# A two-layer decoder: cross scores computed transposed, four score banks, a new order for every engine, and filler matmuls

## The chip, the cores and the metric

The kernel runs on all 8 cores of one Trainium2 chip; each core computes two of the 16 sequences and shares nothing with the others. The time is device microseconds of the slowest core.

## What is computed

Six stages, each followed by a residual sum and a layer norm over 256 features; 128 tokens a sequence.

```
x = LN(x + self_attention(x))         # 16 heads of 16, causal
x = LN(x + cross_attention(x, ctx))   # 32 heads of 8, axial rotary on q and k
x = LN(x + lora_moe_ffn(x))           # 256 -> 1024 -> 256, top 2 of 8 experts
x = LN(x + latent_attention(x))       # 16 heads, latent of 64, causal, rotary
x = LN(x + cross_attention(x, ctx))
x = LN(x + bit_ffn(x))                # ternary weights, 8-bit activations

# the cross attention
q = rope((x @ Wq).reshape(b, n, 32, 8), pos); k, v = split(ctx @ Wkv); k = rope(k, ctx_pos)
w = softmax(einsum('bqhd,bkhd->bhqk', q, k) / sqrt(8))
y = einsum('bhqk,bkhd->bqhd', w, v).reshape(b, n, 256) @ Wout + bout
```

## The kernel before

Each stage is a `Phase`, a unit is one sequence of one phase, so there are 12 units. For every engine the kernel builds a table of steps by name and phase, and `walk` calls them in the order of one string, `SCHEDULE`: a line for each unit, in which `>name` belongs to the next unit and `<name` to the one before. The same string orders all engines; each engine only skips the steps it has no part in. A semaphore for each kind of result orders the engines among themselves.

In a cross unit: `kx` (keys projected, PE), rotated by DVE (L1010, L1016) and POOL (L1345), `kT` (transposed, PE, copied by ACT), POOL's `kT_step` (L1359) that spreads the keys into `kdiag` with a mask for each head, 4 heads in 512 columns; `v`; `xT`, `q`, `qT` the same for the queries. Then for each of 8 groups of 4 heads: `S` (L555, one matmul of 64 rows and 512 columns into `s_bank[g % 2]`, in fp32 two instructions), `R` (L1058, row maximum on DVE), `M` (L1066, maximum subtracted into `shifted`), `X` (L841, exp on ACT), `PT` (L564, four transposes into two banks, L850 two copies on ACT), `PV` (L588, four matmuls into 32-row strips of `pv_bank`; a column of ones in `v_cross` gives the denominator), a copy by ACT (L858), `PO` (L595, transposed back), and on DVE the reciprocal and the product (L1101, L1103). `oT` transposes the result once more, and `y` projects it. Then `y` on DVE adds the residual (`z`, L1115), `stats`, `var`, POOL's power (L1374) and `xn` (L1130) normalise.

`S(g)` waits for `M(g-2)`. The self and the latent phase run through the same steps, with a causal mask added by a matmul (L546). `prep0` to `prep5` (L646, L651) multiply weights of the latent phase between cross steps; they need three raw weights that share memory with `lora_w1` and the raw bit weights, so SP loads `lora_w1` after two of them and the bit weights (`BIT_RAW`, L405) after all six. `wabs0` to `wabs2` (L879) on ACT sum the absolute bit weights, `wsum` adds them up on PE and scales on DVE, `ternary0` to `ternary8` round them on DVE.

Two lines of the schedule:

```python
START = ("warm0 xT warm1 qk qkT angles v S0 S1 R0 M0 sines >xT X0 R1 M1 >qk")
    "X1 PT0 <PO3 S2 S3 <oT0 R2 >kx M2 PV0 <y <stats X2 <var <xn PT1 >kT R3 >v M3 >xT PO0 PV1 X3 PT2 >q PO1 PV2 PT3 "
    "PO2 PV3 >qT PO3 >S0 >S1 >R0 >M0 oT0 >X0 >R1 y stats >M1",
```

## Time and profile before

| | |
|---|---|
| median of 3 runs | 258.09 us (257.82 to 263.32) |
| the profiled execution | 257.71 us; span of its slowest core, 6, 255.6 us |
| spans of the cores | 251.2 to 255.6 us |
| mean granted clock of PE | 0.940 to 0.965 of 2.4 GHz |
| busy share in the span | PE 84%, DVE 68%, PE loads 57%, ACT 47%, POOL 27% |
| instructions | 4323 |
| loaded from memory | 16.9 MB, most of it in the first 50 us |

The profile is of core 6. The span counts from its first to its last instruction; 2.1 us of the execution lie around it.

### The profile page before, as it was taken

Reading aid. Unit: us, or ns where it says so; the run is one execution under the profiler, and the core shown is the slowest. Engines: PE = TensorE matmul, PEld = TensorE weight load, DVE = VectorE, ACT = ScalarE, POOL = GpSimd, SP = SyncE. Lnnn points to the kernel's source line nnn. Section 1 sums busy time; section 2 is a strip of 40 time slices with the busy share of each in tenths; the row PEclk is TensorE's granted clock in tenths of the full one; section 3 lists DMA queues with packets and bytes.
Section 4 is the critical chain, followed back from the end, with each engine's and each line's share of the span. In section 5 each row is a group of like instructions: output and inputs, shape, how many; then the busy total and the mean of one; then the engine's idle time right before and its main releaser. Section 6 shows DMA issues by size and latency. Waiting matters only on the chain.

```text
span 255.6 us, 4323 instructions; the slowest of 8 cores (251.2 to 255.6 us)
## 1 busy us (share of the span) xinstructions
PE 215.6 (84%) x1448; PEld 145.3 (57%) x1448; DVE 174.2 (68%) x450; ACT 120.5 (47%) x289; POOL 68.4 (27%) x91
## 2 busy tenths in 40 slices
...
PEclk9999997999999999999999999999999979979555
...
GB/s 97 185 188 320 329 277 319 95 0 0 3 164 0 4 67 268 162 0 3 0 1 4 0 0 3 0 3 0 0 0 190 0 0 3 0 0 3 1 0 41
DMA packets 9365, 17.43 MB, mean 68 GB/s; under 512 B 4256, under 2 KB 6560, under 8 KB 8320
## 3 DMA queue, kind: packets, MB, share of 16 engines
...
## 4 chain that ended last, share of the span: by engine, by line
PE 53%; DVE 23%; issue 9%; ACT 6%; POOL 5%; DMA 3%; SPq 0%; POOLq 0%; DVEq 0%; ACTq 0%
PE bank L555 10%; PE bank L564 7%; PE bank L588 6%; DVE row_max L1058 3%; PE bank L728 3%; PE bank L520 3%; PE bank L524 3%; DVE shifted L1066 3%; DMA w_self<-in_self_qkv 3%; PE bank L633 2%; PE bank L693 2%; POOL kdiag L1359 2%; PE bank L463 2%; DVE xs L1130 2%; PE bank L583 2%
## 5 line engine op out<-in xcount | busy, mean ns | idle before, releaser
L1058 DVE TENSOR_REDUCE row_max<-bank 128x4 f32<-128x512 f32 x48 | 32.8, 684 | 12.0 <-PE bank L555 10.6
L841 ACT ACTIVATE probs<-shifted 128x512 f32<-128x512 f32 x48 | 30.3, 632 | 20.1 <-DVE shifted L1066 19.4
L1066 DVE TENSOR_TENSOR shifted<-bank,row_max 128x512 f32<-128x512 f32 x48 | 33.2, 691 | 4.2
L850 ACT COPY probsT<-bank 128x256 f32<-128x256 f32 x96 | 30.7, 370 | 5.4 <-PE bank L564 5.0
L564 PE MATMUL bank<-ident,probs 128*128 128x128 f32 x192 | 32.5, 294 | 0.0
L555 PE MATMUL bank<-kdiag,qkT 64*128 64x512 f32 x80 | 30.8, 640 | 0.8 <-DVE shifted L1066 0.6
L1374 POOL TENSOR_TENSOR rs<-var,minus_half 128x1 f32<-128x1 f32 x12 | 6.6, 548 | 88.5 <-DVE var L1126 88.5
L564 PEld LDWEIGHTS bank<-ident,probs 128*128 128x128 f32 x192 | 22.1, 148 | 9.1 <-issue 7.1
L858 ACT COPY ov_sb<-bank 128x128 f32<-128x128 f32 x40 | 10.6, 265 | 25.3 <-PE bank L588 24.6
L588 PE MATMUL bank<-probsT,v_cross 128*32 128x128 f32 x256 | 17.0, 300 | 5.9 <-ACT probsT L850 5.1
L1359 POOL TENSOR_TENSOR kdiag<-qkT,cross_mask 128x512 f32<-128x512 f32 x16 | 17.2, 1106 | 3.2 <-ACT qkT L809 3.2
L1101 DVE RECIPROCAL rec<-bank 128x4 f32<-128x4 f32 x48 | 8.5, 176 | 13.7 <-PE bank L595 12.6
L588 PEld LDWEIGHTS bank<-probsT,v_cross 128*32 128x32 f32 x256 | 7.6, 112 | 13.1 <-issue 7.0
L1391 POOL TENSOR_TENSOR kdiag<-kdiag 128x512 f32<-128x512 f32 x8 | 10.6, 1324 | 14.4 <-DVE kdiag L1053 7.3
L555 PEld LDWEIGHTS bank<-kdiag,qkT 64*128 64x128 f32 x80 | 8.6, 184 | 8.1 <-issue 4.6
L1103 DVE TENSOR_TENSOR o_sb<-bank,rec 128x32 f32<-128x32 f32 (+2 forms) x48 | 11.3, 235 | 1.7
L595 PE MATMUL bank<-ident,ov_sb 128*128 128x128 f32 x40 | 12.2, 305 | 0.0
L1345 POOL TENSOR_TENSOR qk<-rot_a,rot_b 128x256 f32<-128x256 f32 x4 | 3.8, 952 | 25.3 <-DVE rot_b L1016 25.3
L595 PEld LDWEIGHTS bank<-ident,ov_sb 128*128 128x128 f32 x40 | 5.9, 148 | 7.6 <-issue 6.1
L1130 DVE TENSOR_SCALAR xs<-z,mv,rs 128x256 f32<-128x256 f32 x12 | 7.0, 586 | 4.6 <-POOL rs L1374 4.6
L520 PE MATMUL bank<-qcT,w_cat 128*128 128x128 f32 x64 | 8.8, 281 | 1.4 <-issue 0.9
L693 PE MATMUL bank<-xT,w_lora_w 128*128 128x128 f32 x64 | 9.8, 275 | 0.0
...
## 6 DMA issues: line engine op xcount, KB each, us to landing
...
raw<-in_lat_kv SPq DMA_DIRECT2D x1, 1024.0 KB, 9.6
w_lora_w<-in_lat_q SPq DMA_DIRECT2D x1, 1024.0 KB, 12.4
w_lora_w<-in_lora_w SPq DMA_DIRECT2D x1, 1024.0 KB, 5.8
raw<-in_bit_gate SPq DMA_DIRECT2D x1, 1024.0 KB, 6.9
raw<-in_bit_val SPq DMA_DIRECT2D x1, 1024.0 KB, 12.3
raw<-in_bit_out SPq DMA_DIRECT2D x1, 1024.0 KB, 14.3
```

What stands on the lines that cost most here:

```text
L520: mm = pe.matmul(front[:, j * T:(j + 1) * T], w_cat[:, HG * g + j, 0:128], qcT[:, s, :], start=True, stop=True)
L555: mm = pe.matmul(sbank[:, :], qkT[rows, s, g * 2 // ph.groups, :], keys.rearrange("p h t -> p (h t)"), start=not ph.causal, stop=True)
L564: mm = pe.transpose(pT_bank[j // 2][:, j % 2 * T:(j % 2 + 1) * T], probs[:, g % 2, j, :], ident[:, :])
L588: mm = pe.matmul(pv_bank[g % 2][OVW * j:OVW * (j + 1), 0:T], v[:, s, h * step:h * step + OVW], probsT[:, g % 2, j, :], start=True, stop=True)
L595: pe.transpose(pv_bank[g % 2][:, T:2 * T], ov_sb[:, g % 2, :], ident[:, :]).then_inc(sem["po_ps"], 1)
L693: pe.matmul(bank[q][:, f * T:(f + 1) * T], w["lora_w1"][:, c, cols], xT[:, s, c, :], start=(f == 0 and c == 0), stop=False, skip_group_che ...
L841: nc.scalar.activation(probs[:, g % 2, :, :], shifted[:, g % 2, :, :], ACT.Exp, scale=float(ph.scale)).then_inc(sem["p_exp"], 1)
L850: nc.scalar.copy(probsT[:, g % 2, 2 * j:2 * j + 2, :].rearrange("p h t -> p (h t)"), pT_bank[j][:, 0:2 * T]).then_inc(sem["pT_sb"], 1)
L1058: V.tensor_reduce(row_max[:, g % 2, :], s_bank[g % 2][:, :].rearrange("p (h t) -> p h t", h=HG), AX_X, ALU.max).then_inc(sem["row_max"], 1)
L1066: V.tensor_tensor(shifted[:, g % 2, :, :], s_bank[g % 2][:, :].rearrange("p (h t) -> p h t", h=HG), bc(row_max[:, g % 2, :], 2, T), ALU.su ...
L1130: V.tensor_scalar(xs[:, (ph.index + 1) % 2, s, :], z[:, s, :], mv[:, s, 0:1], rs[:, s, :], ALU.subtract, ALU.mult).then_inc(sem["xn_ready" ...
L1359: P.tensor_tensor(kdiag[:, s, HG * g:HG * (g + 1), :], bc(qkT[:, s, 2 + chunk, :], 1, HG), bc(mask, 2, T), ALU.mult).then_inc(sem["k_diag" ...
```

## The change

Cross phases. `self` and cross columns of the weights are laid out anew, so that heads fall into row strips of 32. Queries and keys are kept with gaps: `qx` and `kx` hold each number beside a second one. For the keys the second is 1, for the queries 0, and DVE writes the negated row maxima of the scores into the gaps of the queries. The scores are computed twice: once as before, only to take the maxima (`S_quad`: 4 matmuls of 32 rows and 512 columns into banks 0 to 3, two quads a unit), then transposed, keys in the partitions, from operands that carry 1 and the maximum (`C`: `kTx` and `qdiag`, 64 rows, 512 columns, two groups a step). ACT takes the exponential from the bank straight into `probsT` (`X_cross`). `PV` sums four groups in one accumulation over padded values (`v_pad`) and once more over padded ones for the denominators; `N` on DVE takes one reciprocal of 128x128 and one product for 16 heads, straight into `oT`. The steps `M`, `PT`, `PO`, `oT` and the copies by ACT are gone from the cross phases. New are `kE` (four transposes and a copy), `E` (two transposes, a copy, two masks of 512 columns on POOL, twice a unit), two memsets on POOL.

Self and latent. Each score group has a bank of its own (`s_bank` is banks 0 to 3), and `PT` transposes back into the same bank, with one copy of 512 columns. In self all four groups are computed in one step `S`.

All. Four strings, one for an engine, take the place of `SCHEDULE`. `fill` steps on PE, three matmuls of 128 columns with ones, stand in the lines of cross 1 and bit; the second warm-up grows from 5 to 9 matmuls. The weights of cross 1 share memory with those of cross 0 and are loaded after cross 0's last `y`. `y` of cross 0 waits for preps 2 and 6.

```diff
+ORDER = {
+    "PE": [
+        "warm0 warm1 xT qk qkT v S0 >xT >qk PT0 PT1 >qkT PV0 PV1 >v PO0 PO1 PT2 PT3 PV2 PV3 PO2 >S0 PO3 oT0 y",
+        "PT0 PT1 PV0 PV1 PT2 PO0 PO1 PT3 PV2 PV3 PO2 PO3 oT0 y",
+        "prep0 prep1 kx kT kE v xT q qT >kx S0 >kT >kE E0 >v S1 >xT >q C0 C1 E1 PV0 PV1 PV2 PV3 C2 C3 PV4 PV5 "
+        ">qT PV6 PV7 >S0 y >S1 >E0 prep2",
+        ">xT C0 >ru0 C1 PV0 PV1 E1 PV2 PV3 prep3 C2 C3 PV4 PV5 prep4 PV6 PV7 prep5 >zT y",
+        "H0 spread H1 D0 >xT D1 >ru0 A Y >zT y",
+        "wsum spread H0 >xT H1 >down D0 D1 >cT >Q0 >Q1 >S0 >Q2 >S1 >Q3 >S2 A >PT0 Y y",
+        "PV0 S3 PT1 PT2 >xT PV1 >down PV2 PT3 PV3 >cT >Q0 >Q1 >S0 >Q2 >S1 >Q3 >S2 >>kx oT0 >S3 oT1 >>kT >PT0 "
+        ">PT1 >>kE y",
+        "PV0 PV1 >v PT2 PT3 >xT PV2 >q PV3 >qT oT0 >S0 oT1 >>kx y",
+        "E0 S1 >kT fill0 >kE C0 E1 >v PV0 PV1 >xT C1 >q PV2 PV3 C2 C3 PV4 PV5 >qT fill1 >S0 fill2 PV6 PV7 >S1 "
+        ">E0 y",
+        "C0 C1 PV0 PV1 E1 PV2 PV3 fill0 C2 C3 PV4 PV5 >xqT PV6 PV7 >GV0 >GV1 >GV2 >GV3 fill1 fill2 y",
+        "fill0 fill1 fill2 fill3 fill4 >xqT hT0 >GV0 hT1 >GV1 >GV2 y",
+        "GV3 fill0 fill1 fill2 fill3 fill4 fill5 hT0 hT1 y",
+    ],
...
+        "ru0 wabs0 wabs1 wabs2 zT spread H0 >xT H1 >down D0 D1",
...
+    "DVE": [
+        "xT angles qk sines v R0 M0 R1 M1 >qk R2 M2 R3 M3 PO0 PO1 >v PO2 >R0 PO3 >M0 >R1 >M1 >R2 y >M2 stats "
+        "var >R3 >M3 xn",
+        "PO0 PO1 PO2 PO3 y stats var xn",
+        ">>>>xT xT kx >>xT q >kx R0 R1 R2 R3 R4 R5 R6 R7 N0 >q N1 >R0 >R1 >R2 >R3 y stats var >R4 xn",
+        "R5 R6 R7 >ru0 >ru1 N0 >ru2 >ru3 >ru4 >zT N1 y stats var xn",
+        "W0 W1 D0 >ru0 D1 A >ru1 >ru2 >ru3 >ru4 >zT >>>>xT y stats >wsum var >>ternary0 xn",
...
+                    for _ in range((6, 9)[k]):
...
+                def fill(s, k, ph=ph):
+                    pe.wait_ge(sem["z_ready"], ph.at("z_ready", s, -1))
+                    for _ in range(3):
+                        pe.matmul(back[:, 0:128], ones[:, :], ones[:, :], start=True, stop=True)
...
+                def S_quad(s, i, ph=ph):
+                    before = (ph, s - 1) if s else (phases[ph.index - 1], NB - 1)
+                    if i:
+                        pe.wait_ge(sem["row_max"], ph.at("row_max", s, QG - 1))
+                    elif before[0].kind == "cross":
+                        pe.wait_ge(sem["p_exp"], before[0].at("p_exp", before[1]))
+                    else:
+                        pe.wait_ge(sem["pT_sb"], before[0].at("pT_sb", before[1]))
+                    pe.wait_ge(sem["qkT_sb"], ph.at("qkT_sb", s))
+                    pe.wait_ge(sem["k_diag"], ph.at("k_diag", s, i))
+                    for r in range(QG):
+                        rows = slice(32 * r, 32 * r + 32)
+                        keys = kdc[s][rows, HG * i:HG * i + HG, :]
+                        mm = pe.matmul(bank[r][:, :], qkT[rows, s, i, :], keys.rearrange("p h t -> p (h t)"),
+                                       start=True, stop=True)
+                    mm.then_inc(sem["quad_ps"], 1)
...
+                def C_step(s, p, ph=ph):
+                    pe.wait_ge(sem["q_diag"], ph.at("q_diag", s, p))
...
+                    if p < 2:
+                        pe.wait_ge(sem["row_max"], ph.at("row_max", s, QG + 2 * p + 1))
+                    else:
+                        pe.wait_ge(sem["p_exp"], ph.at("p_exp", s, 2 * p - 3))
+                    for h in range(2):
+                        rows = slice(64 * h, 64 * h + 64)
+                        mm = pe.matmul(bank[2 * (p % 2) + h][:, :], kTx[s][rows, p, :],
+                                       qdiag[s][rows, p, :, :].rearrange("p j t -> p (j t)"), start=True, stop=True)
...
+                def PV_cross(s, g, ph=ph):
...
+                    for j in range(HG):
+                        c0 = PAD + 32 * (16 * i + 4 * j + r) - 8 * r
+                        pe.matmul(o_bank[32 * j:32 * j + 32, 0:T], v_pad[:, s, c0:c0 + 32], probsT[:, g % 2, j, :],
+                                  start=(r == 0), stop=(r == QG - 1), skip_group_check=True)
+                    for j in range(HG):
+                        mm = pe.matmul(o_bank[32 * j:32 * j + 32, T:2 * T], ones_pad[:, PAD - 8 * r:PAD - 8 * r + 32],
+                                       probsT[:, g % 2, j, :], start=False, stop=(r == QG - 1),
+                                       skip_group_check=True)
...
+                def X_cross(s, g, ph=ph):
+                    act.wait_ge(sem["st_ps"], ph.at("st_ps", s, g // 2))
+                    act.wait_ge(sem["pv_ps"], ph.at("pv_ps", s, g - 2))
+                    nc.scalar.activation(probsT[:, g % 2, :, :].rearrange("p j t -> p (j t)"), bank[g % 4][:, :],
+                                         ACT.Exp, scale=float(ph.scale)).then_inc(sem["p_exp"], 1)
...
+                def N_step(s, i, ph=ph):
+                    dve.wait_ge(sem["pv_ps"], ph.at("pv_ps", s, QG * i + QG - 1))
+                    V.reciprocal(den_rec[:, :], pv_bank[i][:, T:2 * T]).then_inc(sem["den_rec"], 1)
+                    dve.wait_ge(sem["den_rec"], ph.at("den_rec", s, i))
+                    V.tensor_tensor(oT[:, s, i, :], pv_bank[i][:, 0:T], den_rec[:, :], ALU.mult).then_inc(sem["o_T"], 1)
...
+                def E_step(s, i, ph=ph):
+                    pool.wait_ge(sem["mT_sb"], ph.at("mT_sb", s, i))
+                    for p in (2 * i, 2 * i + 1):
+                        P.tensor_tensor(qdiag[s][:, p, :, :], bc(qTx[s][:, p, :], 1, HG),
+                                        bc(cross_mask[:, HG:2 * HG], 2, T), ALU.mult).then_inc(sem["q_diag"], 1)
...
-            load_weights(4)
...
+            sp.wait_ge(sem["y_ps"], cross0.at("y_ps", NB - 1))
+            sp.wait_ge(sem["xb_ready"], cross0.at("xb_ready", NB - 1))
+            load_weights(4)
```

## Rows read from the trace of the kernel before

**Rows 1.** The page, parts 1 and 2: busy time by engine; granted clock in 40 slices.
```profile
PE 215.6 (84%) x1448; PEld 145.3 (57%) x1448; DVE 174.2 (68%) x450; ACT 120.5 (47%) x289; POOL 68.4 (27%) x91
...
PEclk9999997999999999999999999999999979979555
```

**Rows 2.** Table by windows: us, busy (count) of PE, PEld, DVE, ACT, POOL, PEclk, DMA share, GB/s.
```profile
220.00:240.00 20.00, 12.77 (x77) 6.39 (x76) 15.87 (x49) 8.24 (x21) 2.79 (x4) 0.81 0.00 1
...
240.00:260.00 20.00, 7.48 (x36) 3.62 (x34) 10.41 (x26) 6.16 (x10) 3.23 (x4) 0.55 0.04 13
```

**Rows 3.** Timeline of DVE, whole span: start us, us, engine, line, operation.
```profile
17.00 0.68 DVE L1058 TENSOR_REDUCE row_max<-bank 128x4 f32<-128x512 f32 x1
...
48.93 0.69 DVE L1058 TENSOR_REDUCE row_max<-bank 128x4 f32<-128x512 f32 x1 [0.84 <-PE bank L555]
...
51.02 0.43 DVE L1115 TENSOR_TENSOR z<-bank,xb 128x256 f32<-128x256 f32 x1
...
100.71 0.42 DVE L1115 TENSOR_TENSOR z<-bank,xb 128x256 f32<-128x256 f32 x1 [4.08 <-PE bank L633]
...
116.16 0.41 DVE L1130 TENSOR_SCALAR xs<-z,mv,rs 128x256 f32<-128x256 f32 x1 [0.66 <-POOL rs L1374]
...
191.86 0.41 DVE L1115 TENSOR_TENSOR z<-bank,xb 128x256 f32<-128x256 f32 x1
...
231.87 0.41 DVE L1115 TENSOR_TENSOR z<-bank,xb 128x256 f32<-128x256 f32 x1
...
253.05 0.41 DVE L1130 TENSOR_SCALAR xs<-z,mv,rs 128x256 f32<-128x256 f32 x1 [0.66 <-POOL rs L1374]
```

**Rows 4.** Timeline of PE, in the self stage and in cross 1.
```profile
21.67 1.12 PE L555 MATMUL bank<-kdiag,qkT 64*128 64x512 f32 x2
...
214.98 1.13 PE L555 MATMUL bank<-kdiag,qkT 64*128 64x512 f32 x4
...
219.80 1.13 PE L555 MATMUL bank<-kdiag,qkT 64*128 64x512 f32 x4
...
221.12 0.43 PE L588 MATMUL bank<-probsT,v_cross 128*32 128x128 f32 x8
```

**Rows 5.** The page, part 5: groups of instructions, busy us and mean ns of one.
```profile
L1058 DVE TENSOR_REDUCE row_max<-bank 128x4 f32<-128x512 f32 x48 | 32.8, 684 | 12.0 <-PE bank L555 10.6
...
L1066 DVE TENSOR_TENSOR shifted<-bank,row_max 128x512 f32<-128x512 f32 x48 | 33.2, 691 | 4.2
...
L564 PE MATMUL bank<-ident,probs 128*128 128x128 f32 x192 | 32.5, 294 | 0.0
...
L1101 DVE RECIPROCAL rec<-bank 128x4 f32<-128x4 f32 x48 | 8.5, 176 | 13.7 <-PE bank L595 12.6
...
L1359 POOL TENSOR_TENSOR kdiag<-qkT,cross_mask 128x512 f32<-128x512 f32 x16 | 17.2, 1106 | 3.2 <-ACT qkT L809 3.2
```

**Rows 6.** Timeline of DVE at the start.
```profile
10.86 0.69 DVE L1000 TENSOR_TENSOR qk<-bank,w_self 128x512 f32<-128x512 f32 x1 [10.86 <-PE bank L463]
...
13.08 1.04 DVE L968 TENSOR_SCALAR ang<-ang 128x8 f32<-128x8 f32 x1
```

**Rows 7.** Timeline of PE between 35 and 65 us.
```profile
35.72 0.60 PE L484 MATMUL bank<-w_cross_kv,ctxT 128*128 128x256 f32 x2
...
43.23 1.65 PE L467 MATMUL bank<-w_cross_q,xT 128*128 128x256 f32 x4
...
53.60 2.00 PE L646 MATMUL bank<-raw,w_lora_w 128*128 128x64 f32 x16
...
63.37 1.03 PE L467 MATMUL bank<-w_cross_q,xT 128*128 128x256 f32 x4
```

**Rows 8.** Bit weights: issue on SP's timeline, the page's parts 6 and 5.
```profile
92.95 0.43 SPq L405 DMA_DIRECT2D raw<-in_bit_out  x1
...
raw<-in_bit_out SPq DMA_DIRECT2D x1, 1024.0 KB, 14.3
...
L879 ACT ACTIVATE w_self<-raw 128x2048 bf16<-128x2048 f32 x3 | 5.7, 1899 | 0.0
```

More of the change, by code:

```diff
@@ L37 @@
 HG = 4
+QG = 4
+PAD = 24
 PVW = 96
@@ new lines, in E_step @@
+                def E_step(s, i, ph=ph):
+                    pe.wait_ge(sem["qk_sb"], ph.at("qk_sb", s))
+                    pe.wait_ge(sem["gaps"], ph.at("gaps", s))
+                    pe.wait_ge(sem["row_max"], ph.at("row_max", s, QG * i + QG - 1))
+                    before = (ph, s - 1) if s else (phases[ph.index - 1], NB - 1)
+                    name = "o_T" if before[0].kind == "cross" else "o_norm"
+                    pe.wait_ge(sem[name], before[0].at(name, before[1]))
+                    for c in range(2):
+                        mm = pe.transpose(pv_bank[i][:, (2 + c) * T:(3 + c) * T],
+                                          qx[s][:, 128 * i + 64 * c:128 * i + 64 * c + 64, :].rearrange("p x e -> p (x e)"),
+                                          ident[:, :])
+                    mm.then_inc(sem["mT_ps"], 1)
@@ L548, in S @@
-                    if ph.kind == "latent":
-                        for j in range(HG):
-                            mm = pe.matmul(sbank[:, j * T:(j + 1) * T], qT[s][:, HG * g + j, :], kT[:, s, :],
-                                           start=False, stop=(j == HG - 1))
-                    else:
-                        rows = slice(g % 2 * 64, g % 2 * 64 + 64)
-                        keys = kdiag[rows, s, HG * (g // 2):HG * (g // 2 + 1), :]
-                        mm = pe.matmul(sbank[:, :], qkT[rows, s, g * 2 // ph.groups, :],
-                                       keys.rearrange("p h t -> p (h t)"), start=not ph.causal, stop=True)
@@ L557, in S @@
-                    mm.then_inc(sem["s_ps"], 1)
+                        pe.matmul(s_bank[g][:, :], identb[:, :], causal[:, :, :].rearrange("p h t -> p (h t)"),
+                                  start=True, stop=False)
+                        for j in range(HG):
+                            mm = pe.matmul(s_bank[g][:, j * T:(j + 1) * T], qT[s][:, HG * g + j, :], kT[:, s, :],
+                                           start=False, stop=(j == HG - 1))
+                        mm.then_inc(sem["s_ps"], 1)
@@ new lines, in S @@
+                        return
+                    if s:
+                        pe.wait_ge(sem["pT_sb"], ph.at("pT_sb", s - 1))
+                    else:
+                        pe.wait_ge(masks_in, 16 * len(MASK_TILES))
+                    pe.wait_ge(sem["qkT_sb"], ph.at("qkT_sb", s))
+                    for r in range(HG):
+                        pe.matmul(s_bank[r][:, :], identb[:, :], causal[:, :, :].rearrange("p h t -> p (h t)"),
+                                  start=True, stop=False)
@@ new lines, in S @@
+                    for c in range(2):
+                        pe.wait_ge(sem["k_diag"], ph.at("k_diag", s, c))
+                        for r in range(HG):
+                            rows = slice(32 * r, 32 * r + 32)
+                            mm = pe.matmul(s_bank[r][:, 2 * T * c:2 * T * (c + 1)], qkT[rows, s, c, :],
+                                           kdiag[rows, s, 2 * c:2 * c + 2, :].rearrange("p h t -> p (h t)"),
+                                           start=False, stop=(c == 1))
+                            if c:
+                                mm.then_inc(sem["s_ps"], 1)
```

260 lines of the change are left out of this document (162 added, 98 removed), and 47 rows, old and new, of tables (ORDER, SCHEDULE).

## The prediction

> **What bounds the kernel now.** I read the page first. PE is busy for 84% of the span and DVE for 68%, and PE's clock falls in the last slices [rows 1]. The table by windows shows what that means at the end: PE is busy 12.8 and 7.5 of 20 us there at clocks of 0.81 and 0.55, where 1.0 is the 2.4 GHz level and the low readings hold stretches at 1.2 GHz [rows 2]. Next I took, from the timeline of DVE, the moments at which each stage hands on (the residual sums z, L1115, and the last L1130) [rows 3]. From sequence 1's z of one stage to that of the next: self ends at 51.0, cross 0 at 100.7, latent at 191.9, cross 1 at 231.9, the last normalisation starts at 253.1. The two cross stages last 49.7 and 40.0 us, lora and latent together 91.2, the tail 23.7. Last the timeline inside a cross stage. Scores come in pairs of groups, from 214.98 to 219.80, a period of 4.82 us for two groups, 19.3 for a sequence of eight [rows 4]. It is a ring: two score matmuls (1.13), maximum and subtraction of each group on DVE (0.68 and 0.69, four in all 2.75), then the bank is free; PE fills it with 4 transposes and the value product of other groups. Neither engine alone fills it; the exchange through two score banks does. Lora and latent are bound by PE itself.
>
> **What the change removes in a cross unit** (one sequence of one cross stage; there are four). DVE: 8 subtractions of 0.69 = 5.5 us, and 8 pairs of reciprocal and product (0.176 and 0.19), 2.9. ACT, which bounds nothing here, loses 16 copies into probsT and 8 into ov_sb. PE: 8 times 4 transposes (0.29 each from start to end, four overlapping in about 0.66) = 5.3, 8 transposes of the sums of about 0.28 = 2.2, four score pairs of 1.13 = 4.5, and 0.4 for oT [rows 4, 5].
>
> **What it adds there.** PE: two quads of scores for the maxima; four pairs for the transposed scores, in the same 64-row form as now, 4 x 1.13 = 4.5; eight small transposes, about 1.5; and a second set of four 32-column matmuls in each PV. Eight such instructions take 0.43 from start to end, with starts spread over 0.15 [rows 4]; sixteen I take at 0.68, so 8 x 0.25 = 2.0 more. No row shows four 32-row tiles. The nearest rows: one group in one row half takes 1.12, two in both halves 1.13 [rows 4]. So a quad costs 1.2 if four tiles run together as two do, 2.3 if they run two by two; I take 1.2, by the row that shows full overlap, and keep +1.1 for each of 8 quads. PE in sum: 12.4 goes, 2.4 + 4.5 + 1.5 + 2.0 = 10.4 comes, 2.0 to 2.1 less in a unit. DVE: 2 reciprocals of 128x128 and products of 0.29. The reciprocal's row is 128x4 in 0.176 [rows 5]; a form of 128 columns is bounded below by the 0.29 of an ordinary operation of this width and above by 0.176 x 8 = 1.4 or so; I take 0.7. Only the second of a unit lies on the path. ACT's exponentials stay (0.63), reading PSUM. POOL: four masks as wide as now, 4 x 1.04, plus two kept of four, two memsets of about 0.3; it has room, but the masks of E sit in the path.
>
> The Trainium skill ("TensorE: Matmul & The Clock Gate", Part 3) tells of four 32-row tiles of 512 columns running 3.07 times as fast as one after another; by that a quad is an estimated 4 x 1.12 / 3.07 = 1.46 us, and the sum below would be 2.1 longer. The same skill ("VectorE: DVE Perf Modes", first hardware budget) says that a reciprocal repeats its divide eight times; by that the wide one is slower than a copy, and no run before shows it.
>
> **A cross unit after the change.** The banks make it serial. Scores for the maxima need all four banks, so they wait for every exponential of the unit before. From the first maximum: 4 maxima 2.75, second quad 1.2 with its start, 4 maxima 2.75, the last pair of C that they hold back 1.4, E1 with its copy 0.9, two POOL masks 2.1, C2 and C3 2.3, the exponentials and PV behind them 3.3, next quad 1.2: 17.9 us. Now it is 19.3 for the ring alone.
>
> **The order, walked through with these rows.** The new lists are per engine, and waits block what is behind them.
> - Start: on DVE the angle chain now stands ahead of the first qk. Between the first qk and the first maximum it took some 5.3, with pieces stretched to 1.04 beside POOL's mask [rows 3, 6]; alone about 3.2, and it can start when the positions are in, at 10.9, so qk leaves at 14.1 where it was 10.86. PE then has v and four causal matmuls ahead of the scores. Maxima begin at 19.3 instead of 17.0, then 16 maxima and subtractions (11.0) and the rest of DVE carry sequence 1's z to 43.7 (was 51.0, with cross work mixed in).
> - Boundary self to cross 0: nothing of cross 0 stands before self's last y on PE. prep0 waits for z, prep1 for prep0's copy: 1.9 + 0.6 + 1.9 + hops = 4.7, two rows of 2.00 less their overlap and a 512-column copy [rows 7]; behind them kx, kT, kE, v, xT, q and qT go one after another through PE, DVE, POOL and ACT, 18 links, 11.7 us in sum. The same front (without kE) took 35.72 to 48.93 = 13.2 while mixed with self [rows 3, 7], so 11 to 13. First maximum at 60.1, was 48.9: 11.2 late. In it DVE's constants wait for w_lora_w1, whose transfer starts at prep1's copy; it should land at about 55, just ahead of q's rotation at 55.8.
> - Cross 0: two units and the last preps, 60.1 to z at 98.9, 38.8 where 51.8 were: -13.0. Net -1.8.
> - Lora and latent: their work is unchanged, but on PE wsum stands ahead of lora 1, and on DVE ahead of lora 0's variance. wsum needs three ACT sums of 1.90 + 0.19, these need the raw bit weights, these start after prep5's copy (97.4). Last issue plus landing took 92.95 + 14.3 - 92.10 = 15.2 [rows 8]: 112.6, sums to 118.9, lora 0's xn at 122, was 116.2. PE stands still for 3.6; H0 starts 1.5 later than now; later queries wait 2.4 more for DVE; against that 3.2 of cross 1's work is no longer inside. z of latent at 196.2: +4.3.
> - Cross 1: 196.2 to 233.2, 37.0 for 40.0. The second unit must wait for the first's banks and stands 1.3 behind two fills and four GV. +1.3.
> - Tail: 21.9 for 23.7, as the fills keep PE nearer 2.4 GHz and sequence 0 has gone ahead. -0.5.
> - Clock: at the boundary PE has some 8 us of work in 16, less than in the window with 0.81 [rows 2]. The q matmuls took 1.65 there and 1.03 at the full clock [rows 7]. If the front and its first quad run at 1.2 GHz, +3; half of it is likely, and 1 for gaps of 0.2 between tile forms. I take +2.5 in all.
>
> Sum: -0.5 + 2.5 = +2.0. The profiled execution took 257.7 (span 255.6 and 2.1 around it); 259.7, and as its median is 0.4 higher, I say **260**.
>
> **Rivals.**
> (a) Same, 260, chance 0.42: what PE and DVE lose in work goes into exposed fronts.
> (b) Faster, 249, chance 0.30: the fronts hide and PE's total decides. Then 4 x 2.1 = 8.4 come off 257.7: 249. For it: PE is 84% busy, and DVE loses 4 x 6.4 us. Against: the order leaves the boundaries bare. It decides if the first cross maximum comes before 54 and xn of lora 0 before 117.
> (c) Slower, 268, chance 0.28: PE falls to 1.2 GHz within the cross stages. A unit has about 12 us of PE work (C 4.5, quads 2.4, PV 5), half of it on the path: +6 for each unit at 1.2 GHz, so two units +12, less what the fills return. For it: the last windows [rows 2], and less dense work than now. Against: most slices read 9 [rows 1]. It decides from one whole unit on. Quads that run two by two (+8.8) would end here too.
>
> **How the numbers follow.** About 2% (5 us) is what measuring can tell from no change: below 253 is faster, above 263.3 slower. Chances 0.30, 0.42, 0.28. The case (a) alone spans 253 to 264. The range takes in (b) with 3 us of room, and (c) with one mishap more: **246 to 270**.
>
> **What would show it.** Right: first cross maximum near 60, z of cross 0 near 99, an idle PE of 3 to 4 us behind ACT's sums, period from quad to quad near 18, quads of 1.2. Wrong: the maximum at 50, DVE's wsum waiting for nothing, quads of 2.3, reciprocals above 1.4, a clock below 0.9 in the cross windows.

## The result and the profile after

The changed kernel took 269.0 us (267.71 to 269.7) where the kernel before took 258.9: a ratio of 1.04, with a 95% interval of 1.033 to 1.047. Slower, by 10 us. (Ratios leave disturbed runs out and medians don't, so the two need not agree to the last tenth.)

The page of the changed kernel, parts 1 and 2; above, the same two lines of before are [rows 1].

```profile
PE 216.9 (81%) x1758; PEld 154.9 (58%) x1758; DVE 146.7 (55%) x370; ACT 95.8 (36%) x185; POOL 80.3 (30%) x109
...
PEclk9959997555779999999689999999999999999998
```

DVE has lost 27 us of work, about as forecast (4 x 6.4 us). PE has lost none: 12.9 us of small matmuls with ones are in its 216.9 (51 of them, two instructions each), and what ran at the lower clock counts double. The clock's dip has moved: it was in the last slices, and is now in slices 7 to 12, from 40 to 80 us, where self hands on to cross 0. The table by windows puts a number on it (columns as in [rows 2]).

```profile
40.00:60.00 20.00, 14.08 (x61) 10.59 (x58) 3.69 (x13) 3.35 (x8) 5.28 (x8) 0.58 0.25 77
60.00:80.00 20.00, 14.35 (x50) 6.16 (x50) 6.60 (x14) 3.19 (x8) 6.12 (x8) 0.65 0.00 0
...
120.00:140.00 20.00, 14.38 (x82) 13.11 (x83) 12.88 (x38) 9.37 (x12) 2.78 (x2) 0.83 0.21 72
...
220.00:240.00 20.00, 18.21 (x246) 10.22 (x242) 12.22 (x31) 7.38 (x16) 6.10 (x7) 1.00 0.01 2
240.00:260.00 20.00, 16.46 (x148) 12.96 (x136) 17.23 (x45) 8.20 (x14) 4.35 (x5) 1.00 0.00 1
```

Against [rows 2], the end is repaired (1.00 for 0.81 and 0.55). The front of cross 0 pays, and there is a second, smaller dip, 0.83, between 120 and 140 us, in lora and latent. DVE's timeline of the changed kernel gives the moments at which the stages hand on, as [rows 3] do for the kernel before.

```profile
12.43 0.69 DVE L1140 TENSOR_TENSOR qk<-bank,w_self 128x512 f32<-128x512 f32 x1
...
20.21 0.69 DVE L1198 TENSOR_REDUCE row_max<-bank 128x4 f32<-128x512 f32 x1 [2.71 <-PE bank L678]
...
45.04 0.42 DVE L1269 TENSOR_TENSOR z<-bank,xb 128x256 f32<-128x256 f32 x1 [2.87 <-PE bank L758]
...
70.89 2.48 DVE L1205 TENSOR_REDUCE rot_a<-bank 128x4 f32<-128x512 f32 x4 [1.30 <-PE bank L564]
...
109.40 0.42 DVE L1269 TENSOR_TENSOR z<-bank,xb 128x256 f32<-128x256 f32 x1 [1.58 <-PE bank L758]
...
133.22 0.41 DVE L1284 TENSOR_SCALAR xs<-z,mv,rs 128x256 f32<-128x256 f32 x1 [0.44 <-POOL rs L1540]
...
210.22 0.42 DVE L1269 TENSOR_TENSOR z<-bank,xb 128x256 f32<-128x256 f32 x1 [1.68 <-PE bank L758]
...
245.94 0.41 DVE L1269 TENSOR_TENSOR z<-bank,xb 128x256 f32<-128x256 f32 x1
...
264.20 0.41 DVE L1284 TENSOR_SCALAR xs<-z,mv,rs 128x256 f32<-128x256 f32 x1 [0.66 <-POOL rs L1540]
```

From sequence 1's z of a stage to the next: cross 0 takes 64.4 us (before 49.7), lora and latent 100.8 (91.2), cross 1 35.7 (40.0), the last stage up to its last normalisation 18.3 (21.2). So two stretches lose 14.7 and 9.6, two gain 4.3 and 2.9, and self ends 6.0 earlier (45.0 for 51.0): 11.1 in sum, the difference between the two last normalisations (264.20 and 253.05). The same cross stage code gains in one place and loses in the other, which already points away from its arithmetic.

These are the slowest core's numbers, core 1's, and the eight cores of this one execution do not agree on all of them. From self's z to the first cross maximum, every core takes 25.8 us. But cross 0 takes 64.4 to 66.9 us (before, 49.7 on every core), and lora and latent take 95.2 to 100.8 (before, 91.2 on every core). So only 4.0 of the 9.6 us in lora and latent are lost by every core. The other 5.6 are core 1's, and its timeline shows where they begin: at `wsum`, which waits for the bit weights. The issue of their transfer with the time to its landing, and PE's `wsum`, on core 1 and on core 0, which takes 95.2:

```profile
raw<-in_bit_out SPq DMA_DIRECT2D x1, 1024.0 KB, 15.4
130.20 0.58 PE L784 MATMUL bank<-w_stat,ones 128*128 128x3 f32 x2 [4.05 <-ACT w_self L1018]
...
raw<-in_bit_out SPq DMA_DIRECT2D x1, 1024.0 KB, 11.7
126.14 0.38 PE L784 MATMUL bank<-w_stat,ones 128*128 128x3 f32 x2 [0.42 <-ACT w_self L1018]
```

The same transfer landed 3.7 us later on core 1, PE stood still 4.05 us for 0.42, and towards the end of this wait the clock fell to 0.50 for 7 us. A wait of this kind doesn't fix the loss by itself: core 7 waited 2.04 and kept its clock, and took 96.3; core 4 waited 2.31, later ran at 0.5 from 143 to 150 us, and took 98.3.

PE's timeline at the boundary from self to cross 0 shows what the time consists of there.

```profile
43.12 1.88 PE L758 MATMUL bank<-w_self,oT 128*128 128x256 f32 x4 [0.46 <-ACT oT L1002]
45.61 3.65 PE L771 MATMUL bank<-raw,w_lora_w 128*128 128x64 f32 x16 [0.61 <-DVE z L1269]
49.93 3.68 PE L771 MATMUL bank<-raw,w_lora_w 128*128 128x64 f32 x16 [0.67 <-ACT w_cat L1008]
...
56.49 0.70 PE L538 MATMUL bank<-ident,qk 128*128 128x128 f32 x2 [1.92 <-POOL qk L1505]
...
62.34 2.07 PE L514 MATMUL bank<-w_cross_q,xT 128*128 128x256 f32 x4 [0.46 <-ACT xT L915]
...
68.66 2.09 PE L564 MATMUL bank<-kdiag,qkT 32*128 32x512 f32 x8
...
88.12 1.14 PE L564 MATMUL bank<-kdiag,qkT 32*128 32x512 f32 x8
```

A prep takes 3.65 and 3.68 where it took 2.00, q 2.07 where it took 1.03 [rows 7], and the same quad 2.09 here and 1.14 twenty microseconds later. That is a granted clock of 0.50, the 1.2 GHz level. Ahead of the fall, from 38 to 43 us, PE worked in short pieces with gaps of 0.47, 0.53 and 1.19 us. On this core the clock came back at 71 us and fell once more from 74 to 77; on four others the last low stretch ended only at 80 to 82, 11 to 12 us into the cross stage.

### The profile page after: what moved, and what is told of

It is laid out like the page before. It is cut to its first block, busy times and chain, and to the rows that moved or that the text cites. A ratio compares the mean times of both kernels' runs of the same rounds, so it can differ in the third digit from the quotient of the medians.

```text
span 266.8 us, 4584 instructions; the slowest of 8 cores (260.7 to 266.8 us)
## 1 busy us (share of the span) xinstructions
PE 216.9 (81%) x1758; PEld 154.9 (58%) x1758; DVE 146.7 (55%) x370; ACT 95.8 (36%) x185; POOL 80.3 (30%) x109
## 4 chain that ended last, share of the span: by engine, by line
PE 52%; DVE 19%; DMA 8%; issue 8%; ACT 8%; POOL 3%; SPq 1%; POOLq 0%; DVEq 0%; ACTq 0%
PE bank L593 6%; DMA raw<-in_bit_out 6%; PE bank L758 3%; PE bank L606 3%; PE bank L564 3%; PE bank L771 3%; DVE rot_a L1205 3%; PE bank L704 3%; PE bank L609 2%; DMA ang<-in_pos 2%; ACT w_self L1018 2%; PE bank L514 2%; PE bank L641 2%; PE bank L818 2%; PE bank L662 2%
## 5 line engine op out<-in xcount | busy, mean ns | idle before, releaser
L1205 DVE TENSOR_REDUCE rot_a<-bank 128x4 f32<-128x512 f32 x32 | 20.0, 682 | 10.6 <-PE bank L564 10.6
L973 ACT ACTIVATE probsT<-bank 128x512 f32<-128x512 f32 x32 | 17.4, 595 | 17.1 <-PE bank L593 13.5
L1512 POOL TENSOR_TENSOR kdiag<-kdiag,cross_mask 128x512 f32<-128x512 f32 x16 | 16.6, 1058 | 19.6 <-ACT kdiag L943 19.5
L593 PE MATMUL bank<-kdiag 64*128 64x512 f32 x64 | 16.7, 627 | 1.0 <-POOL kdiag L1512 1.0
L489 PE MATMUL bank<-ones 128*128 128x128 f32 x102 | 12.9, 279 | 1.9 <-DVE z L1269 1.6
L1198 DVE TENSOR_REDUCE row_max<-bank 128x4 f32<-128x512 f32 x16 | 11.0, 685 | 5.8 <-PE bank L678 4.2
L606 PE MATMUL bank<-probsT,v_pad 128*32 128x128 f32 x256 | 13.3, 280 | 0.5 <-ACT probsT L973 0.3
L609 PE MATMUL bank<-probsT,ones_pad 128*32 128x128 f32 x256 | 12.9, 273 | 0.0
L1220 DVE TENSOR_TENSOR shifted<-bank,row_max 128x512 f32<-128x512 f32 x16 | 11.0, 690 | 1.3 <-issue 0.2
L981 ACT ACTIVATE probs<-shifted 128x512 f32<-128x512 f32 x16 | 10.1, 634 | 4.2 <-DVE shifted L1220 3.9
L818 PE MATMUL bank<-xT,w_lora_w 128*128 128x128 f32 x64 | 11.2, 303 | 0.0
L688 PE MATMUL bank<-ident,probs 128*128 128x128 f32 x64 | 9.5, 279 | 1.4 <-ACT probs L981 1.2
## 6 DMA issues: line engine op xcount, KB each, us to landing
raw<-in_bit_out SPq DMA_DIRECT2D x1, 1024.0 KB, 15.4
```

Source lines behind the costliest of these rows:

```text
L489: pe.matmul(back[:, 0:128], ones[:, :], ones[:, :], start=True, stop=True)
L593: mm = pe.matmul(bank[2 * (p % 2) + h][:, :], kTx[s][rows, p, :], qdiag[s][rows, p, :, :].rearrange("p j t -> p (j t)"), start=True, stop= ...
L606: pe.matmul(o_bank[32 * j:32 * j + 32, 0:T], v_pad[:, s, c0:c0 + 32], probsT[:, g % 2, j, :], start=(r == 0), stop=(r == QG - 1), skip_gro ...
L609: mm = pe.matmul(o_bank[32 * j:32 * j + 32, T:2 * T], ones_pad[:, PAD - 8 * r:PAD - 8 * r + 32], probsT[:, g % 2, j, :], start=False, stop ...
L818: pe.matmul(bank[q][:, f * T:(f + 1) * T], w["lora_w1"][:, c, cols], xT[:, s, c, :], start=(f == 0 and c == 0), stop=False, skip_group_che ...
L973: nc.scalar.activation(probsT[:, g % 2, :, :].rearrange("p j t -> p (j t)"), bank[g % 4][:, :], ACT.Exp, scale=float(ph.scale)).then_inc(s ...
```

## The experiments

My theory after the result: the work of the new cross form is not what costs; the order leaves boundaries bare, and there the clock falls. The rivals were the extra work, the exchange through four banks, and the gating by the bit weights. The table sums up the runs (us; first cross maximum; z of cross 0, sequence 1; from there to z of latent; from there to z of cross 1; from there to the last normalisation; median time, and ratio to the kernel before). All but the last two columns are of one core, the slowest of the profiled execution. Where two kernels share their code up to a point, such a figure still differs: z of cross 0 came at 108.2 to 115.2 us on the eight cores of e4, at 108.9 to 111.4 on those of the changed kernel, and nothing ahead of it differs between the two. A difference of two or three us in that column says little by itself; where it matters, the text gives the other cores.

| kernel | first max | z cross 0 | lora+latent | cross 1 | end | time | ratio |
|---|---|---|---|---|---|---|---|
| before | 48.9 | 100.7 | 91.2 | 40.0 | 21.2 | 258.9 | |
| changed | 70.9 | 109.4 | 100.8 | 35.7 | 18.3 | 269.0 | 1.040 |
| e1 | 62.7 | 101.4 | 99.7 | 35.7 | 18.3 | 259.8 | 1.004 |
| e2 | 54.8 | 106.0 | 99.7 | 35.7 | 18.0 | 264.6 | 1.023 |
| e3 | 70.4 | 110.3 | 103.3 | 35.7 | 18.3 | 272.1 | 1.053 |
| e4 | 71.5 | 112.4 | 99.2 | 35.7 | 21.1 | 272.6 | 1.054 |
| e5 | 73.5 | 114.3 | 99.9 | 36.7 | 18.3 | 271.8 | 1.049 |
| e6 | 53.8 | 98.8 | 99.8 | 35.7 | 18.3 | 257.7 | 0.995 |
| e8 | 54.3 | 101.0 | 99.9 | 36.7 | 18.3 | 259.5 | 1.003 |
| e9 | 71.6 | 113.9 | 92.2 | 35.8 | 18.3 | 266.2 | 1.023 |
| e10 | 55.7 | 103.5 | 92.2 | 35.8 | 18.3 | 254.1 | 0.977 |
| e11 | 53.9 | 101.2 | 92.2 | 35.8 | 18.3 | 251.7 | 0.974 |
| e12 | 51.3 | 96.4 | 93.7 | 35.7 | 18.3 | 249.4 | 0.966 |

**e1: small matmuls in the boundary, nothing moved.**

```diff
+ def heat(s, k):  # 3 or 12 matmuls, ones x ones, into a free score bank
-"PT0 PT1 PV0 PV1 PT2 PO0 PO1 PT3 PV2 PV3 PO2 PO3 oT0 y",
-"prep0 prep1 kx kT kE v xT q qT >kx S0 ...
+"PT0 PT1 PV0 PV1 heat0 PT2 PO0 PO1 heat0 heat0 PT3 heat0 PV2 PV3 PO2 PO3 heat0 oT0 heat0 y",
+"heat0 prep0 heat0 prep1 kx heat1 kT heat0 kE heat0 v heat0 xT heat0 q heat1 qT heat0 >kx S0 ...
```

> The changed kernel with small matmuls with ones (3 or 12 of 128x128, into a score bank that is free there) between the steps of PE from the middle of self's sequence 1 to the first quad of cross 0; nothing else is moved. Clock theory: in the changed kernel the granted clock between 44 and 68 us is 0.50, preps took 3.65 and 3.68, q 2.07, the first quad 2.09. With PE kept busy the clock stays at or near 1.0 in these windows, a prep takes about 1.9, q 1.05, the quads 1.15; links hidden in that sum are worth some 7 us, the added matmuls cost 1 to 2 where a gap is shorter than they are: first cross maximum at 65 instead of 70.9, whole time 264 instead of 269.0. Rival (the serial order of the front and not the clock is what costs, or the added matmuls eat what the clock gives): first maximum at 70 or later, time 268 to 271.

Measured: 259.8 us, ratio 1.004 (1.000 to 1.008), so 9.2 us less than the changed kernel from matmuls whose results nobody reads. PE's timeline of e1:

```profile
44.30 1.97 PE L776 MATMUL bank<-raw,w_lora_w 128*128 128x64 f32 x16
...
46.94 2.00 PE L776 MATMUL bank<-raw,w_lora_w 128*128 128x64 f32 x16
...
56.30 1.08 PE L519 MATMUL bank<-w_cross_q,xT 128*128 128x256 f32 x4
57.23 2.84 PE L488 MATMUL bank<-ones 128*128 128x128 f32 x24
...
61.39 1.14 PE L569 MATMUL bank<-kdiag,qkT 32*128 32x512 f32 x8
```

Preps, q and quad are back at 2.0, 1.08 and 1.14, and the first maximum comes at 62.67, 8.2 us earlier. 1.3 of these were there already at self's first maximum (18.9 for 20.2), ahead of the edit, and still at self's z (43.73 for 45.04). From self's z to the first cross maximum it took 18.9 us for 25.8, on every one of the eight cores of both: 6.9 us are the clock's price in the boundary, and the 18.9 of preps and serial front still stand bare. The clock theory holds, and the rival is out; the whole gained more than the 5 us that the theory gave.

**e2: the front of cross 0 moved into self's sequence 1, preps behind the first quad.**

```diff
+"PT0 PT1 >kx PV0 PV1 >kT PT2 >kE PO0 PO1 >v PT3 >xT PV2 PV3 >q PO2 PO3 oT0 >qT y",
+"S0 prep0 >kx E0 >kT prep1 S1 ...
```

> The changed kernel with the front of cross 0, sequence 0 (kx, kT, kE, v, xT, q, qT on PE and their steps on DVE, ACT and POOL) mixed into the unit of self's sequence 1, where the kernel before had it, and prep0 and prep1 after the first quad, under the maxima; DVE's wait for lora's constants goes to the end of cross 0. Order theory (the bare boundary costs): first cross maximum at 48 to 52 instead of 70.9, PE's clock in 44:68 near 1.0, some of it lost again because self's y comes 1 to 3 later and the preps come into the cross stage: z of cross 0, sequence 1, at 93 to 97 instead of 109.4, whole time 256 to 259. Rival (the four score banks, the second set of PV matmuls and the wide reciprocal make the units themselves longer): the first maximum moves but z of cross 0 stays above 102, time 264 or more. Rival (the bit weights set the end of lora): z of cross 0 moves and xn of lora's sequence 0 (133.2) moves by less than half of it.

Measured: 264.6, ratio 1.023 (1.018 to 1.028). The first maximum came at 54.76, 2.8 behind the range of the order theory, and z of cross 0 at 106.0: the first rival's numbers came true, though not its reason. DVE's fifth maximum waited 9.8 us for the second quad; in PE's timeline of e2, kT of sequence 1 waits for POOL and holds prep1 and the quad, at the lower clock again:

```profile
61.69 0.70 PE L538 MATMUL bank<-ident,qk 128*128 128x128 f32 x2 [3.79 <-POOL qk L1505]
62.18 3.51 PE L771 MATMUL bank<-raw,w_lora_w 128*128 128x64 f32 x16
65.62 2.09 PE L564 MATMUL bank<-kdiag,qkT 32*128 32x512 f32 x8
```

**e3: wsum and the absolute sums behind the work they blocked.**

```diff
-"wsum spread H0 >xT H1 >down D0 D1 >cT ...    # PE
+"spread H0 >xT H1 >down D0 wsum D1 >cT ...
-... y stats >wsum var >>ternary0 xn           # DVE
+... y stats var xn                            # wsum and ternaries from D0 on
```

> The changed kernel with the sum of the bit weights moved later: ACT's three absolute sums between the steps of lora's sequence 1, PE's wsum behind D0, DVE's wsum and the ternaries behind it. Theory: PE's idle 4.05 ahead of wsum and H0 and H1 at half clock (1.06 for 0.61) go, DVE no longer stands 3.2 ahead of lora 0's variance: xn of lora's sequence 0 at 129 instead of 133.2, z of lora's sequence 1 at 161 to 162 instead of 165.8, whole time 265 instead of 269.0. Rival (the ternaries, now later, hold DVE up in latent, or PE's total decides there anyway): xn of lora moves, z of latent's sequence 1 (210.2) moves by less than 1, time 268 to 270.

Measured: 272.1, ratio 1.053 (1.047 to 1.058): slower still. Lora's first xn came 2.0 us behind its z, where it had come 6.5 behind, so the wait named in the prediction did go. But the stretch to latent's z took 103.3 for 100.8. On the other seven cores it took 100.5 to 100.7, 5 more than on the cores of the changed kernel that hardly waited. Other waits and the lower clock took its place, and the rival holds. PE's timeline of e3, at the second latent query:

```profile
146.08 2.05 PE L641 MATMUL bank<-qcT,w_cat 128*128 128x128 f32 x8 [3.42 <-DVE kdiag L1193]
```

PE stood still for 3.42 us, and the eight matmuls behind took 2.05 where they take 1.13 at the full clock.

**e4: the matmuls with ones of the last two stages taken out again.** The diff drops all `fill` steps from PE's order.

> The changed kernel without its 102 small matmuls with ones in the gaps of cross 1 and bit. Theory (they return something and cost next to nothing): the clock of the last windows falls to 0.6 to 0.8 from 1.00 and 0.82, the end comes 1 to 3 us later, time 270 to 272. Rival (their 12.9 us of PE work stand in the path and are part of the slowdown): time 265 to 267, with the same or a better clock.

They are 102 instructions, 51 matmuls. Measured: 272.6, ratio 1.054 (1.048 to 1.061), 3.6 more than with them. The end takes 21.14 for 18.26, on the eight cores 21.0 to 21.6 for 18.3 on every one: this 2.9 is what they are worth. The rest of the 3.6 lies ahead of the first of them. Cross 1 is the same 35.7 with and without. In the table by windows of e4 the clock reads 0.83 and 0.69 where the changed kernel has 1.00 and 0.91:

```profile
240.00:260.00 20.00, 10.38 (x97) 5.67 (x88) 14.59 (x34) 7.90 (x13) 3.80 (x4) 0.83 0.01 1
260.00:280.00 20.00, 3.08 (x16) 1.73 (x16) 5.43 (x19) 2.51 (x4) 1.47 (x2) 0.69 0.04 13
```

**e5: e3, with all nine ternary steps moved out of lora's and latent's first units.**

```diff
-">ternary1 W0 >ternary2 >>ternary3 W1 >down ... >>ternary4 D1 >Q0 >>>ternary5 >Q1 ...
+"W0 W1 >down >norm D0 D1 >Q0 >Q1 >R0 >Q2 >M0 >R1 >M1 >Q3 wsum A ...   # ternaries from the next unit on
```

> The changed kernel with the sum of the bit weights behind D0 of lora's sequence 1, as in e3, and with all nine ternary steps (1.2 to 2.2 us of DVE each) moved out of lora's and latent's units: they start under latent's sequence 1 and end in cross 1, in gaps of DVE of 1.3 to 4.0 us. Theory (six ternaries stood ahead of latent's first queries and their exchange on DVE, from 131 to 152 us): z of cross 0 to z of latent, both of sequence 1, takes 93 to 95 us instead of 100.8 (changed kernel) and 103.3 (e3), DVE's long share between 140 and 152 falls and PE's idle there with it, whole time 262 to 264 instead of 269.0. Rival (PE's own work sets this stage, or the ternaries cost as much in their new places): the stage stays over 98, or cross 1 (z to z 35.7) grows by more than 3; time 267 or more.

Measured: 271.8, ratio 1.049 (1.038 to 1.060). The stretch took 99.9 (98.5 to 99.9 on the eight cores), and cross 1 grew by 1.0: my theory fell. With the ternaries gone PE still stood between the first queries, and the clock was at 0.50 for 10 to 11 us of this stretch on every core.

**e6: e1's matmuls and a better front** (kx one unit earlier, each front step behind a value product of self, E0 and both quads ahead of prep1).

```diff
+"PT0 PT1 PV0 PV1 heat0 PT2 >kT PO0 PO1 heat0 PT3 >kE PV2 PV3 heat0 >v PO2 PO3 >xT heat0 oT0 heat0 >q y heat0",
+"qT S0 prep0 E0 S1 >kx prep1 >kT >kE >v >xT C0 >q C1 E1 PV0 ...
```

> The small matmuls of e1 and a front of cross 0, sequence 0, that starts one step earlier than in e2 and stands behind self's own steps on every engine (kx at the end of unit 0, kT, kE, v, xT and q each behind a value product or a y of self); E0, prep0 and prep1 behind the first quad. Theory (the boundary holds a serial front of some 12 us that self's sequence 1 can hide): first cross maximum at 51 to 54 (e1 62.7, e2 54.8), self's z at 46 to 48 (e2 52.4), z of cross 0's sequence 1 at 94 to 97 (e1 101.4), whole time 252 to 255. Rival (the front only changes places with self's steps and the preps, as in e2, where the time from the first maximum to sequence 0's z rose from 21.0 to 33.7): z of cross 0 not below 100, time 259 to 262.

Measured: 257.7, ratio 0.995 (0.991 to 1.000). The first maximum came at 53.8 as expected, but z of cross 0 only 2.6 before e1's, as self's z moved to 50.6 and the preps went into the unit. The time lies between what the theory (252 to 255) and the rival (259 to 262) gave. Of 8.9 us won at the first maximum (62.67 to 53.80), 6.3 were given back in the stage.

**e7: the kernel before, with matmuls with ones in bit's gaps.** PE's steps `fill` (three matmuls) stand ten times ahead of xqT and eight times behind it.

> The kernel before, with 18 times three small matmuls with ones in the gaps of PE in bit, and nothing else of the change: that part alone. Clock theory: the GV matmuls of sequence 1 (3.60 for eight at 237.9) fall to about 2, the last y (1.87) to 1.1, the window 240:260 shows a clock near 0.9 instead of 0.55; the end comes 2 to 4 us earlier, 254.5 to 256.5 instead of 258.5. Rival (the gaps of bit are set by DVE and ACT, so the clock of PE is worth nothing there, or the small matmuls stand in the path): 258 to 260.

Measured: ratio 1.003 (0.995 to 1.010), no gain, as the rival said. The clock did rise, but the filling was too long. In PE's timeline of e7, on a core with a mean clock of 0.997:

```profile
228.04 6.96 PE L441 MATMUL bank<-ones 128*128 128x128 f32 x60 [0.17 <-DVE z L1121]
...
235.68 1.89 PE L760 MATMUL bank<-w_self,xqT 128*128 128x512 bf16 x8
```

The eight GV matmuls took 1.89 where they had taken 3.60 in the kernel before, but the batch ahead of them took 7.0 us in a gap that had been 4.85 (each matmul here is two instructions, and costs 0.23). The last stage took 22.5 us where it took 21.2, on every core of both. So this run tells nothing on what a batch of the right size would give that kernel; that was not tried.

**e8: e6 and e5 together.**

> The changed kernel with e6's front and small matmuls and e5's place for the sum and the ternaries: its arithmetic is that of the changed kernel, only orders and matmuls with ones differ. If the slowdown came from the order and the clock and not from the work of the transposed scores, the gains add: 269.0 less 15 (e6) less 6 (e5) is 246 to 250, below the kernel before. Rival (the new form of the cross stages costs what it saves): 255 or more, and the two gains don't add.

Measured: 259.5, ratio 1.003 (0.999 to 1.006). The forecast had added 15 us for e6 and 6 for e5; e6 gave 11.3, and e5 none. The rival's number came true, 255 or more, but e10 takes away its reason.

**e9: the order of lora and latent near that of the kernel before.**

```diff
-"wsum spread H0 >xT H1 >down D0 D1 >cT >Q0 >Q1 >S0 >Q2 >S1 >Q3 >S2 A ...
+"spread H0 >xT >down H1 >cT >Q0 D0 >Q1 D1 >Q2 >S0 >Q3 >S1 wsum A >S2 ...
-">xT C0 >ru0 C1 PV0 PV1 E1 PV2 PV3 prep3 C2 C3 PV4 PV5 prep4 PV6 PV7 prep5 >zT y",
+">xT C0 prep3 >ru0 C1 PV0 PV1 E1 PV2 prep4 PV3 C2 C3 prep5 PV4 PV5 PV6 PV7 >zT y",
```

> The changed kernel, without the matmuls with ones and the early front of the other runs, but with the order of lora and latent put back near that of the kernel before: D0 and D1 between the first latent queries instead of ahead of them, preps 3 to 5 one step earlier, ACT's three absolute sums as soon as the raw weights are in, wsum behind S1, ternaries behind the queries. Theory (second bare boundary: in the changed kernel down, norm, cT and the queries stood alone behind H and D, PE was busy 2.3, 3.1 and 2.9 of 4 us from 140 to 152): from sequence 1's z of cross 0 to that of latent it takes 92 to 95 us instead of 100.8 (before 91.2), the whole 261 to 264 instead of 269.0. Rival (clock and waits only move, as in e5 where this stretch stayed at 99.9): 98 or more, whole time 267 or more.

Measured: 266.2, ratio 1.023 (1.012 to 1.034), and 92.2 us for the stretch on every core, within 1.0 of the kernel before. Against the changed kernel this is 8.6 less on the slowest core and 3.0 to 3.3 less on the cores that hardly waited for the bit weights. PE's timelines show it. The changed kernel first, then e9:

```profile
145.03 1.09 PE L645 MATMUL bank<-qcT,w_cat 128*64 128x128 f32 x8
147.03 1.13 PE L641 MATMUL bank<-qcT,w_cat 128*128 128x128 f32 x8 [0.91 <-DVE kdiag L1193]
148.09 1.09 PE L645 MATMUL bank<-qcT,w_cat 128*64 128x128 f32 x8
150.25 0.38 PE L659 MATMUL bank<-causal,identb 128*128 128x512 bf16 x1 [1.07 <-POOL kdiag L1557]
```

```profile
142.19 1.09 PE L644 MATMUL bank<-qcT,w_cat 128*64 128x128 f32 x8
143.21 1.16 PE L828 MATMUL bank<-zT,w_lora_b 96*128 96x128 f32 x8
144.20 1.08 PE L640 MATMUL bank<-qcT,w_cat 128*128 128x128 f32 x8
145.21 1.09 PE L644 MATMUL bank<-qcT,w_cat 128*64 128x128 f32 x8
146.23 1.16 PE L828 MATMUL bank<-zT,w_lora_b 96*128 96x128 f32 x8
```

With D0 and D1 spent ahead of the queries, PE waits after each query for DVE and POOL. Between them, they fill exactly that. In this stretch the granted clock of e9 is 1.00 throughout, on every core. The total gained only 2.8, less than forecast, as cross 0 took 68.1 for 64.4: 1.2 more between its two z, where preps 3 to 5 now stand earlier, and 2.5 more ahead of the first, where the clock stayed at 0.50 until 80 us. These 2.5 are no effect of the edit: the code there is that of the changed kernel, three of whose cores took as long. e9 changes the place of D, of the preps, of the sums and of the ternaries at once; e3 and e5 show that the last two alone, in the places that these runs gave them, give nothing. Between D and the preps it doesn't separate. With the preps the transfer of the bit weights starts 3.1 us earlier against z of cross 0, and `wsum` stands 20 us later, so e9 takes away the wait for them as well.

**e10: e6 and e9 together.**

> e6 (the earlier front of cross 0 with small matmuls with ones between its steps) and e9 together: the changed kernel's arithmetic, orders near those of the kernel before at both places. If both boundaries are independent causes: e6's 257.7 less e9's gain of 5 to 8, so 250 to 253, below the kernel before (258.6) by 2 to 3%. Rival (the cross stages themselves or PE's total hold the kernel where it is): 256 or more.

Measured: 254.1, ratio 0.977 (0.970 to 0.985), 1.1 above the theory's range. Faster than both kernels, by 1.5 to 3.0% of the kernel before. The gains add, nearly (11.3 and 2.8; together 14.9), so the two boundaries are separate causes, and the rival (the new cross form or PE's total holds the kernel) is out.

**e11: e10 with more matmuls with ones** (`back` as their target, between kT, kE, v, xT and C0 of the first cross unit).

> e10 with more small matmuls with ones: 12 instead of 3 ahead of kT in self's sequence 1, and six times three in the gaps behind prep1 in the first cross unit, where e10 shows a granted clock of 0.69, 0.74 and 0.50 from 60 to 72 us (C 2.08 and q 2.07 for 1.13). Clock theory: these windows rise to about 1.0, sequence 0's z of cross 0 comes 2 to 3 us earlier after the first maximum (e10: 55.65 to 84.71, 29.1), the whole 251 to 252.5 instead of e10's 254. Rival (this stretch is set by the preps and the chain of waits, or the added matmuls delay as much): 253.5 to 256.

Measured: 251.7, ratio 0.974 (0.969 to 0.978). The clock from 60 to 72 us reads 0.93, 1.00 and 1.00 where e10 has 0.69, 0.74 and 0.50. From the first maximum to sequence 0's z it took 28.5 for 29.1, though; most of the 2.3 that z of cross 0 gained was there at the first maximum. The time fits the forecast, but not for its reason. On five cores of e10 this piece took 26.3 and on six of e11 28.5, so there the added matmuls cost 2 us. The middle of the eight spans is 248.8 in e10 and 249.1 in e11; only the slowest core came nearer (252.3 to 250.0).

**e12: e10 with the first qk ahead of the angle chain.**

```diff
-"xT angles qk sines v R0 M0 ...    # DVE
+"xT qk angles v sines R0 M0 ...
-"xT sines qkT >xT X0 ...           # ACT
+"xT qkT sines >xT X0 ...
```

> e10 with DVE's first qk ahead of the angle chain, as in the kernel before, and ACT's first qkT ahead of the sines: the start part of the change undone. In e10 the chain runs from 9.8 to 12.9 and the first qk starts at 12.94 behind it, though PE had its product at about 10.4. Theory of the record: qk leaves DVE 2.5 earlier, and so do the first maximum (19.6) and self's first z (34.3), whose path has no other wait; whole time 1.5 to 2.5 below e10's 254. Rival (self waits for v's weights, the masks or the memsets on POOL instead): the first maximum moves by less than 1 and the time stays within 1 of e10.

Measured: 249.4, ratio 0.966 (0.960 to 0.972), 4.7 below e10, twice the forecast, and 19.6 below the changed kernel. DVE's timelines, e10 first, then e12:

```profile
12.94 0.69 DVE L1144 TENSOR_TENSOR qk<-bank,w_self 128x512 f32<-128x512 f32 x1
...
19.62 0.69 DVE L1202 TENSOR_REDUCE row_max<-bank 128x4 f32<-128x512 f32 x1 [2.06 <-PE bank L682]
```

```profile
10.12 0.69 DVE L1144 TENSOR_TENSOR qk<-bank,w_self 128x512 f32<-128x512 f32 x1 [10.12 <-PE bank L514]
...
15.28 0.69 DVE L1202 TENSOR_REDUCE row_max<-bank 128x4 f32<-128x512 f32 x1
```

qk leaves 2.8 earlier, the first maximum 4.3: the rest is clock again. In e10, v and the four causal matmuls took 2.08 and 1.64 (granted clock 0.84 and 0.74 from 12 to 20 us); in e12 they took 1.13 and 1.03. Of the 7.1 us that separate z of cross 0 in the two rows of the table, 3.8 are left between the middle cores (100.0 and 96.2); the rest is that e10's row is of a core later than the others. e11 and e12 together were not run.

## Why the prediction was off by 9 us, point by point

The forecast was 260 within 246 to 270, with "same" the likeliest; the kernel is slower. 269.0 lies inside the range, at its upper edge, and beside rival (c)'s 268, but for other reasons than (c) gave, so that the range held is in part luck. The sign of being wrong that the prediction named, a clock below 0.9 in the cross windows, came: 0.58 and 0.65. Going through the steps:

- **Start.** Predicted: first maximum at 19.3, self's z at 43.7. It was 20.21 and 45.04 (17.4 to 20.2 and 42.7 to 45.6 on the eight cores). Right. e12 shows what this part of the order costs, 4.7 us of the whole time.
- **Boundary self to cross 0.** Predicted: first maximum at 60.1, 11.2 late. It was at 70.89, 22.0 late. This is the step that failed, and the term is "the clock, +2.5 in all". I gave the front +3 at 1.2 GHz and took half, although the kernel before showed a q of 1.65 in the same place [rows 7], and I left the preps out of that sum: they alone cost 1.65 and 1.68 more. The other 1 us of the 2.5, for gaps between tile forms, no run shows. e1 measures the clock's price in this boundary at 6.9. The other 3.9 of the 10.8 that the first maximum came late are 1.3 at self's z (45.04 for 43.7) and 2.5 in the front itself, which took 18.9 in e1, its added matmuls included, where the walk had 16.4.
- **Cross 0 from the first maximum to z.** Predicted 38.8, measured 38.5. That is the slowest core; on the eight it took 38.5 to 41.1, with the clock at 0.50 in part of it. From first quad to first quad 19.5 (68.66 to 88.12) where I had 17.9; it began at the lower clock. At the full clock, from z of sequence 0 to that of sequence 1, it took 17.5 on every core.
- **Quad and reciprocal.** Predicted 1.2 and 0.7, measured 1.14 and 0.96, both within their bounds. The Trainium skill ("TensorE: Matmul & The Clock Gate", Part 3) had led to an estimate of 1.46 for a quad; the trace has 1.14 and decides. That a reciprocal repeats its divide (the Trainium skill, "VectorE: DVE Perf Modes", first hardware budget) is borne out in its direction: 0.956 for 128x128 against 0.29 for the product of that width.
- **Lora and latent.** Predicted 97.3 by way of the bit weights' transfer: an idle PE of 3.6 behind ACT's sums. On the slowest core the transfer took 15.4 behind its issue and PE stood 4.05, as forecast, and that core took 100.8. On the four cores where PE stood 0.42 or less it took 95.2 to 95.5. So 5.6 of the 9.6 lost go with the wait and the lower clock behind it, near the 6.1 that the prediction gave to the stretch. What it left out is the 4.0 that every core lost in work that it had called "unchanged". e9 takes them back to 1.0 with its order of queries, D and preps; how they divide between waits and clock (the four cores have 3 us at 0.50 there) no run shows. That the weights' wait alone was no cure shows in e3, where it goes and the stretch grows.
- **Cross 1.** Predicted 37.0, measured 35.7. The new form, at full clock and with its front mixed in, is 4.3 us shorter. Not all of that is its own: the kernel before ran some 7 us of this stage at 0.50 on its slowest core. The same code in e7, on the five cores whose clock was full through the stage, took 38.4, so 2.7 are the form's and 1.6 the clock's.
- **End.** Predicted 21.9 with what lies behind the last z, measured 20.9 (245.94 to 266.8). e4 shows the matmuls with ones to be worth 2.9 there; I had given them 1.8.
- **Rival (b)** said that with fronts hidden the kernel is faster by PE's saving, to 249. The changed kernel's order did not allow it; e12, with the same arithmetic, more matmuls with ones and other orders, took 249.4. That the two numbers meet does not show (b)'s reason: e12 holds 2.9 us at the end that (b) did not count. **Rival (c)** named the clock, and its place only in part: most of the low clock lay in the preps and fronts ahead of C and PV, and in cross 1 there was none.
